# Constant products into a spare PSUM bank at TensorE's pauses in a chunked three-stage block

## The diff under test

A helper issues n products, 128 stationary columns by 256 moving ones, of the first weight matrix with itself, into a bank that no other piece holds at that time. Nothing reads the results. It is called at the places in the diff: 13 products (22 in the last chunk) at the turn of norm n4 in every chunk, 46 in the first attention, 18 at the norm behind it, and most of the others in the last two chunks. At n4 the helper first waits until the second FFN's sum has been read out of bank 5. Two waits for a weight's low part are made explicit as well.

```diff
+        def pe_warm(pe, bank, n):
+            for _ in range(n):
+                nc.tensor.matmul(banks[bank][:, 0:T], qkvg[0][:, 0, 0:P], qkvg[0][:, 0, 0:T], start=True, stop=True)
+
         @per_chunk
         def pe_norm_turn(pe, c, n):
+            if n is n4:
+                pe.wait_ge(x_added, place["f2", c] + 1)
+                pe_warm(pe, 5, 13 if c < CHUNKS - 1 else 22)
+            if n is n2 and c == 0:
+                pe_warm(pe, 6, 18)
+            if n is n1 and c == 1:
+                pe_warm(pe, 6, 10)
+            if n is n5 and c >= CHUNKS - 2:
+                pe_warm(pe, 0, 22)
             if n is n1:
                 after(pe, n2.done["full"], c)
...
         def pe_gate_up(pe, c, f, j, low):
             unit = HT * place[f.key, c] + j
+            if f is f3 and c == CHUNKS - 1 and j == 0:
+                pe_warm(pe, 0, 6)
...
         def pe_keys(pe, c):
             pe.wait_ge(n1.done["lo"], c + 1)
+            if c == 0:
+                pe.wait_ge(weight_lo, 2)
...
         def pe_keys_values(pe, c, tt):
             if tt == 0:
                 pe.wait_ge(n1.done["lo"], c + 1)
+                if c == 0:
+                    pe.wait_ge(weight_lo, 2)
...
         def pe_scores(pe, c, f, pair):
 
+            if c == 0 and f == 1 and pair == 1:
+                pe_warm(pe, 6, 8)
...
         def pe_values(pe, c, f):
+            if c == 0:
+                pe_warm(pe, 6, 8)
             pe.wait_ge(probs_made, 8 * c + 4 * f + 4)
...
         def pe_project(pe, c):
+            if c == 0:
+                pe_warm(pe, 6, 22)
             pe.wait_ge(y_lo, c + 1)
...
         def pe_scan_skip(pe, c):
+            if c == CHUNKS - 1:
+                pe_warm(pe, 0, 22)
             pe.wait_ge(n4.done["full"], c + 1)
...
         def pe_collect(pe, c, sp):
             g = SP * c + sp
+            if c == CHUNKS - 1 and sp >= SP - 2:
+                pe_warm(pe, 0, 12)
             pe.wait_ge(outs_made, g + 1)
```

## The computation

```python
x = x + attn_a(_layernorm(x))   # retention with decay, 16 heads, then a gated FFN (682 hidden)
x = x + ffn(_layernorm(x))      # gated FFN with integer weights, 704 hidden
x = x + attn_b(_layernorm(x))   # selective scan, 16 states for each of 256 features
x = x + ffn(_layernorm(x))      # the same integer-weight FFN again

scores = einsum('bhsd,bhtd->bhst', q, k) * decay_mask
ret = groupnorm(einsum('bhst,bhtd->bhsd', scores, v))
y = silu(h @ wg) * ret @ wo
# scan: h = dA_t * h + dBu_t ;  y_t = sum over states of h * C_t
```

## The kernel as it stood

| | |
|---|---|
| median time (lowest to highest) | 700.78 us (699.95 to 702.27) |
| profiled execution, its span | 700.93 us, 699.1 us |
| TensorE products, busy share of the span | 584.3 us, 84% |
| VectorE, GpSimd, ScalarE busy | 505.3, 430.0, 376.7 us |
| mean granted TensorE clock | 0.917 of full speed |
| TensorE's share of the chain that ended last | 65% |
| granted clock at 35.0 to 52.5, 70.0 to 87.5, 122.5 to 140.0 us | 0.74, 0.79, 0.71 |
| granted clock at 332.5 to 350.0, 402.5 to 420.0, 472.5 to 490.0 us | 0.80, 0.90, 0.90 |
| granted clock at 612.5 to 630.0, 630.0 to 647.5, 682.5 to 700.0 us | 0.72, 0.70, 0.89 |
| GpSimd busy at 630.0 to 665.0 us | 31.97 of 35.0 us |

### Its profile

The page is one execution under the profiler, slowest core; times in us unless marked ns, Lnnn a source line. Parts: engine busy times, 40 slices in busy tenths (PEclk is TensorE's granted clock), DMA queues, the critical chain, the costliest instruction groups (busy, mean ns, idle before and its releaser), DMA issues.

```text
span 699.1 us, 11941 instructions
## 1 busy us (share of the span) xinstructions
PE 584.3 (84%) x4384; PEld 527.8 (75%) x4384; DVE 505.3 (72%) x1033; ACT 376.7 (54%) x747; POOL 430.0 (62%) x390
## 2 busy tenths in 40 slices
PE   0574899798989997999899989998999888945637
PEld 0453888697879987998899879987998777845526
DVE  3655655389769986998599859994899578846733
ACT  3423424655576567656675567556754564445311
POOL 0150221378858875887678777777877667938940
PEclk9975799799999999999899999999999999976958
DMA  8600000231113121311041103120412042122300
GB/s 311 223 1 0 1 1 1 46 108 67 27 36 119 61 61 41 114 61 63 20 130 57 63 22 125 51 71 3 135 48 74 5 124 88 46 70 84 91 15 15
DMA packets 26924, 46.84 MB, mean 67 GB/s; under 512 B 2800, under 2 KB 9456, under 8 KB 26736
## 3 DMA queue, kind: packets, MB, share of 16 engines
q1 hardware_dynamic: 26864, 46.05, 20.4%
HBM read 43.68 MB, written 2.36 MB: 66 GB/s over the span
## 4 chain that ended last, share of the span: by engine, by line
PE 65%; DVE 11%; POOL 9%; ACT 7%; issue 5%; DMA 3%; SPq 1%; POOLq 0%; DVEq 0%; ACTq 0%
PE bank L302 31%; PE bank L354 15%; PE bank L506 6%; PE bank L417 4%; POOL hbuf L991 3%; POOL hbuf L979 3%; PE bank L320 3%; PE bank L444 2%; DVE n_stats L716 2%; DVE hbuf L907 2%; DMA raw_w<-w_dram 2%; ACT gated L744 1%; POOL n_rstd L936 1%; DVE xr L784 1%; PE bank L453 1%
## 5 line engine op out<-in xcount | busy, mean ns | idle before, releaser
L907 DVE TENSOR_TENSOR_SCAN hbuf<-bank,hstate,hbuf 128x256 f32<-128x256 f32 x256 | 177.4, 735 | 44.4 <-ACT bank L646 41.3
L979 POOL TENSOR_TENSOR hbuf<-du,b_rep 128x1024 f32<-128x1024 f32 x64 | 151.9, 2380 | 45.5 <-PE bank L506 39.3
L991 POOL TENSOR_TENSOR hbuf<-hbuf,c_rep 128x1024 f32<-128x1024 f32 x64 | 152.1, 2377 | 5.2
L646 ACT ACTIVATE bank<-delta,a_neg 128x256 f32<-128x256 f32 x256 | 111.6, 469 | 73.7 <-DVE hbuf L907 73.3
L302 PE MATMUL bank<-in_f_hi,gu_hi 128*128 128x256 f32 x384 | 109.5, 312 | 6.7 <-DVE hid L774 5.3
L302 PE MATMUL bank<-in_f_lo,gu_hi 128*128 128x256 f32 x384 | 99.7, 287 | 0.0
L936 POOL TENSOR_TENSOR n_rstd<-n_var,cst 128x2 f32<-128x2 f32 (+1 forms) x40 | 31.2, 779 | 108.8 <-DVE n_var L721 81.7
L354 PE MATMUL bank<-dn_int,hid 128*128 128x256 f32 x384 | 89.6, 381 | 1.5 <-issue 1.5
L564 ACT ACTIVATE hid<-bank,gate_half 128x256 f32<-128x256 f32 x96 | 45.3, 471 | 82.0 <-PE bank L302 80.0
L506 PE MATMUL bank<-cst,hbuf 128*128 128x128 f32 x512 | 77.2, 301 | 10.9 <-POOL hbuf L991 10.9
L302 PEld LDWEIGHTS bank<-in_f_hi,gu_hi 128*128 128x128 f32 x384 | 74.9, 195 | 13.5 <-DVE hid L774 6.1
(11 more groups left out here) (156 smaller groups left out, 1293.0 us busy)
## 6 DMA issues: line engine op xcount, KB each, us to landing
c_rep<-bc_dram SPq DMA_DIRECT2D x64, 256.0 KB, 3.7
b_rep<-bc_dram SPq DMA_DIRECT2D x64, 256.0 KB, 3.4
xr<-x_dram SPq DMA_DIRECT2D x8, 256.0 KB, 5.9
out_dram<-xr SPq DMA_DIRECT2D x8, 256.0 KB, 2.3
raw_w<-w_dram SPq DMA_DIRECT2D x2, 768.0 KB, 11.7
raw_gu<-w_gu_dram SPq DMA_DIRECT2D x2, 768.0 KB, 12.8
raw_qkvg<-w_qkvg_dram SPq DMA_DIRECT2D x2, 512.0 KB, 7.4
cst<-consts_dram SPq DMA_DIRECT2D x1, 1024.0 KB, 9.8
```

Source lines behind the costliest of these rows:

```text
L646: nc.scalar.activation(banks[6][:, ft * T:(ft + 1) * T], delta[:, c % 2, ft, :], ACT.Exp, scale=a_neg[:, k:k + 1]).then_inc(decay_made, 1)
L907: nc.vector.tensor_tensor_scan(h, banks[6][:, ft * T:(ft + 1) * T], h, hstate[:, n, ft:ft + 1], ALU.mult, ALU.add).then_inc(scanned, 1)
L979: nc.gpsimd.tensor_tensor(hbuf[:, g % 3], du[:].unsqueeze(1).to_broadcast([P, 2, FT, T]), b_rep[:, g % RING].unsqueeze(2).to_broadcast([P, ...
L991: nc.gpsimd.tensor_tensor(h, h, c_rep[:, g % RING].unsqueeze(2).to_broadcast([P, 2, FT, T]), ALU.mult).then_inc(outs_made, 1)
```

## Expected

Where the change acts most, TensorE's half clock was taken to lie on the chain, with GpSimd setting the pace at the end until 665 us. Sum: 700.8 - 5 - 2 - 1.5 - 3.5 + 1 = 689.8 us, range 682 to 697.

## On the chip

The edit saved 1.5% of the run time.

The changed kernel takes 689.35 us (median of four, 687.6 to 690.99) against 700.37 us beside it: a ratio of 0.985, with a 95% interval of 0.9818 to 0.9882, or 11.0 us less. (Ratio and interval are estimated from all executions and differ a little from the quotient of the two medians.) The profiled execution took 690.99 us with a span of 689.2 us, 9.9 us less than the span before.

What follows compares the result with a forecast made beforehand.

Steps and rivals of the forecast that it cites:

- The head: First attention, 43 to 83 us: some 16 us of chain products at half clock, up to 8 us to win, 5 expected.
- The first n4 turn: Turn at 122 to 140 us, with the clock at 0.71: should give another 2 us.
- The steady chunks: Chunk turns: little to win, some 0.2 us per chunk, 1.5 us over seven; 13 fillers fit a 3.9 us pause.
- The end: GpSimd sets the pace until 665 us; slow products after that give up to 5 us, 3.5 expected.
- Fillers still running when real work comes free give back about 1 us: Whole kernel: fillers not yet finished when real work is ready cost about 1 us of the gain.
- the forecast's way to end slower: In TensorE's queue, fillers at 0.24 us each leave the clock low and delay ready work: about 713 us; chance of slower 0.08.

## Afterwards

### Why the prediction was right, and which terms were off

The forecast was 689.8 us, and 689.35 us was measured. Its reason held: at the start and at the end of the kernel TensorE's products are rungs of a ladder of waits, they ran at half clock, and constant products ("fillers") in the pauses kept the clock at or near 2.4 GHz. **The main cause of the measured gain is that the products on the chain of the first attention and behind the last scan ran at full clock again, and two runs show it by place: with the 64 fillers of the first chunk alone (and the code placed so that a pause at a branch stays away) the kernel took 694.1 us, 5.9 less than before; with the fillers of the end alone it took 695.73 us, 4.1 less. Together that is 10.0 of the 11.0 us.** Of the fillers at the n4 turn alone, nothing: 699.52 against 699.85 us.

How the gain splits is known only roughly. By the intervals the first chunk alone gave 2.8 to 7.0 us and the end alone 2.0 to 5.1, and with all fillers but the first chunk's the kernel took 692.81 us, so that the first chunk's add only 3.5 us to the others. The terms of the forecast, by the one trace of each kernel:

- The head. The forecast put some 16 us of products at half clock between 43 and 83 us, so up to 8 us to win, and expected 5. By the traces before and after it was 6.1 us; the five traced kernels without these fillers and the three with them differ by 4.1 to 6.6. The attention's 32 products fell from 1.98 to 1.12 us; the 12 projection products stayed at 2.94 us, since the clock had fallen again in the wait ahead of them (0.64 from 56 to 60 us) in spite of 22 fillers.
- The first n4 turn, at 122 to 140 us, was expected to give 2 us because its clock was 0.71. It gave none at its place: the fillers kept 1.00 until 120 us, but from 122 to 128 us, behind a wait of 1.94 us for GpSimd, the clock was 0.50 again. The input products of the scan took 2.93 us before and after, and the 30 products behind them start 6.12 us earlier, as the head had already put them. The stretch behind that gave 0.8 us, of which 0.47 is the pause at the branch (0.99 us before, 0.52 after), which no clock explains.
- The steady chunks: "some 0.2 us per chunk, 1.5 us" was too much. The forecast took the mean of two periods, 71.51 us at a clock of 0.80 and 71.06 at 0.90, and spread it over seven chunks; the turns at 0.90 had cost nothing against the 71.07 us at 1.00. The four periods gave 0.5 us together, 0.44 of it at the one turn of 0.80. With the turn fillers alone every period was 71.05 to 71.07 us. The turn is 11.2 us of VectorE, GpSimd and ScalarE, with 0.55 us of TensorE in it. Nor was there one pause of 3.9 us for the fillers there: that was all the idle time in 17.5 us, and its longest piece was 2.4 us, still enough for 13 fillers.
- The end: 3.5 us expected, 4.1 measured, 2.8 of them behind the last scan and 1.3 ahead of it. GpSimd's stretch was as long as before, as the forecast had it: 41.57 us from its first drive to the last collecting products before, 41.48 after. It set the pace until 672 us, not 665.
- "Fillers still running when real work comes free give back about 1 us": this did not happen; no filler stands in the chain of waits. They took 41.1 us, 0.15 us each, and not the 0.24 of the forecast's way to end slower. Instead 1.6 us were lost between 484 and 600 us, which the forecast did not have. In the eight kernels traced, that stretch takes 112.7 us where the clock is 1.00 in both windows from 560 to 595 us (two kernels), 113.6 where the second has 0.90 (three), and 115.2 to 115.3 where both have 0.90 or 0.91 (three). Which it is does not follow the fillers: the kernel with chunk 0's fillers and that with the turn's have 115.2, the one with chunk 0's and moved code 112.7.

So the nearness of 689.8 to 689.35 is partly luck: by the traces the head and the end gave more than forecast, the first turn and the steady chunks less, and the loss of 1 us came from another place. The four executions of the changed kernel alone run from 687.6 to 690.99 us.

The total of the half clock would have misled. The Trainium skill ("TensorE: Matmul & The Clock Gate", Terms) puts the penalty at about the time throttled times (1 - K/N), where K/N is the share of full clock. By that an estimate from the 82 us of half clock that went is 41 us. The measured span fell by 9.9, and the measurement decides: the products other than fillers took only 23.5 us less, so much of that half clock had passed while TensorE waited, and some half of the 23.5 us lay beside a longer chain.

### What to carry to other kernels

Cheap constant products in TensorE's pauses paid here where short products and waits alternate on the chain, and paid nothing where the pause is ended by a chain of other engines, with the clock there at 0.90: compare the period of a turn that happened to run at full clock with each of its neighbours, one by one, before writing any. Put a price on half clock by the pieces of the chain that run slow, not by the mean clock. And when a part of a change tested alone gives nothing, compare the start times of the same pieces in both traces before believing it: here 64 products and their weight loads had moved the code behind a branch, and the pause that came of it took back 3.7 of the 6.45 us won.

### What the runs showed of the hardware that was not expected

Where TensorE reads a flag and branches, its list has a pause without a releaser, 0.42 to 0.99 us in eight kernels, and in two of them, whose lists ahead of the branch are equally long (one of them without a single filler), a second one of 2.79 and 2.87 us two products later. Moving the code by 46 instructions removed that second pause in the traced execution. The Trainium skill ("Advanced Engine Details and Errata", Control Flow Timing) gives a compare-and-branch about 108 ns. The first pause is about four times that and more, but it holds the reading of the flag too, and no run parts the two.

The clock of a stretch without fillers differs from trace to trace in the same code: the unfilled head reached the same 24 products of chunk 0 between 82.71 and 84.87 us in five kernels, the filled one between 78.26 and 78.58 in three. Whether that is the kernel or the execution no run here parts.
